# Causal mask of a second attention layer: from TensorE to VectorE and GpSimd

### What does this kernel compute?

```python
q, k, v = split_heads(x @ w_q), split_heads(x @ w_k), split_heads(x @ w_v)
scores = jnp.einsum('bhqd,bhkd->bhqk', q, k) * scale          # b=1, h=16, q=k=1024, d=16
scores = jnp.where(jnp.tril(jnp.ones((s, s), dtype=bool)), scores, -jnp.inf)
probs = jax.nn.softmax(scores, axis=-1)
attn = jnp.einsum('bhqk,bhkd->bhqd', probs, v).transpose(0, 2, 1, 3).reshape(b, s, 256)
return attn @ w_o
```

### What was edited?

The mask matmuls of both passes are gone. In the first pass the piece that holds the diagonal is no longer reduced by `tensor_reduce`, but by `tensor_tensor_reduce`, which adds a bfloat16 mask of 512 columns (zeros, and the triangle in the last 128) and takes the minimum in one instruction, and writes the masked scores to a scratch tile. In the second pass the exponentials of a diagonal block are taken unmasked, and after the fourth head of a quad one GpSimd `affine_select` writes zero above the diagonal in all four heads' slots (4x128 columns); eight of the twelve quads of a group are diagonal. Their weighing moves two units later in TensorE's order, and waits for the select.

```diff
+        LATE = 2
+        DIAGONALS = [n for n, (j, c) in enumerate(QUADS) if is_diagonal(j, c)]
+        WEIGH_AT = [n * HG + HG - 1 + (LATE if n in DIAGONALS else 0) for n in range(NQ)]
...
+            def keep_causal(g, quad):
+                first = g * NU + quad * HG
+                pool.wait_ge(b_e, first + HG)
+                slots = pt1[:, first % PT1_RING:first % PT1_RING + HG, 0:P]
+                pool.affine_select(out=slots, in_=slots, compare_op=ALU.is_ge, fill=0.0, base=0,
+                                   pattern=[[0, HG], [1, P]], channel_multiplier=-1).then_inc(b_m, 1)
...
-            def minimum(dst, ready, width, bank):
+            def minimum(entry, ready, bank):
+                n, c = entry
+                width = key_chunks(n // HG)[c][1]
                 dve.wait_ge(a_sc, ready)
-                dve.tensor_reduce(dst, ps[:, bank:bank + -(-width // BANK), :].rearrange("p b n -> p (b n)")[:, 0:width],
-                                  AX_X, ALU.min).then_inc(a_min, 1)
+                if c < len(key_chunks(n // HG)) - 1:
+                    dve.tensor_reduce(low[:, c, n:n + 1], ps[:, bank, 0:width], AX_X, ALU.min).then_inc(a_min, 1)
+                else:
+                    if ready > HG:
+                        dve.wait_ge(a_min, ready - HG)
+                    dve.tensor_tensor_reduce(masked[:, ready % HG, 0:width], ps[:, bank, 0:width], wide_mask[:, BANK - width:BANK],
+                                             1.0, BIG, ALU.add, ALU.min, low[:, c, n:n + 1]).then_inc(a_min, 1)
...
-                last = c == len(key_chunks(i)) - 1
-                ins = mm(ps[:, bank, 0:m], qs[0:KS, h, i * P:(i + 1) * P], ks[0:KS, h, k0:k0 + m], True, not last)
-                if last:
-                    ins = mm(ps[:, bank, m - P:m], identb[:], maskb[:], False, True)
-                return ins
+                return mm(ps[:, bank, 0:m], qs[0:KS, h, i * P:(i + 1) * P], ks[0:KS, h, k0:k0 + m], True, True)
...
-                diagonal = q0 == j * P
-                ins = mm(ps[:, n % AHEAD, 0:q1 - q0], ks[:, g * HG + h, j * P:(j + 1) * P],
-                         qs[:, g * HG + h, q0:q1], True, not diagonal)
-                if diagonal:
-                    ins = mm(ps[:, n % AHEAD, 0:P], identb[:], maskt[:], False, True)
-                ins.then_inc(b_s, 1)
+                mm(ps[:, n % AHEAD, 0:q1 - q0], ks[:, g * HG + h, j * P:(j + 1) * P],
+                   qs[:, g * HG + h, q0:q1], True, True).then_inc(b_s, 1)
...
+                if quad in DIAGONALS:
+                    pe.wait_ge(b_m, g * len(DIAGONALS) + DIAGONALS.index(quad) + 1)
...
-                    if u % HG == HG - 1:
-                        weigh(g, u // HG)
+                    for group_, quad in weighs_at(g, u):
+                        weigh(group_, quad)
+            for group_, quad in weighs_at(G1, 0) + weighs_at(G1, 1):
+                weigh(group_, quad)
```

More of the change, by code:

```diff
@@ L215, in two_layers @@
         xh = keep.tile("xh", [P, KT, T], F32R)
+        xl_at = keep.at
         xl = keep.tile("xl", [P, KT, T], F32R)
+        masked = Region(xl_at).tile("masked", [P, HG, BANK], F32)
         ident = keep.tile("ident", [P, P], F32)
@@ L219, in two_layers @@
         maskb = keep.tile("maskb", [P, P], BF16)
-        maskt = keep.tile("maskt", [P, P], BF16)
+        wide_mask = keep.tile("wide_mask", [P, BANK], BF16)
         stats = keep.tile("stats", [P, TT, 6], F32)
@@ L372, in two_layers @@
         b_s, b_e, b_v, b_o, b_att = (sem("b_" + n) for n in ("s", "e", "v", "o", "att"))
+        b_m = sem("b_m")
         s_vz, s_vg, s_ones = sem("s_vz"), sem("s_vg"), sem("s_ones")
@@ L422, in two_layers, with is_diagonal, weighs_at @@
         AHEAD = 3
+        LATE = 2
         OT_AFTER = (HALF_DONE[0] + 1) * HG + 3
+        def is_diagonal(j, c):
+            return j * P >= c * BANK
+        DIAGONALS = [n for n, (j, c) in enumerate(QUADS) if is_diagonal(j, c)]
+        WEIGH_AT = [n * HG + HG - 1 + (LATE if n in DIAGONALS else 0) for n in range(NQ)]
+        def weighs_at(g, u):
+            before = [(g - 1, n) for n in range(NQ) if g > 0 and WEIGH_AT[n] == NU + u]
+            return before + [(g, n) for n in range(NQ) if WEIGH_AT[n] == u]
         def query_cols(j, c):
@@ L627, in _ @@
             pool.memset(maskb[:], 0.0).then_inc(s_pool, 1)
-            pool.memset(maskt[:], 0.0).then_inc(s_pool, 1)
+            pool.memset(wide_mask[:], 0.0).then_inc(s_pool, 1)
             pool.iota(iota_i[:], [[0, TT], [1, E]], base=0, channel_multiplier=0).then_inc(s_pool, 1)
@@ L635, in _ @@
                                pattern=[[-1, P]], channel_multiplier=1).then_inc(s_const, 1)
-            pool.affine_select(out=maskt[:], in_=maskt[:], compare_op=ALU.is_ge, fill=BIG, base=0,
-                               pattern=[[1, P]], channel_multiplier=-1).then_inc(s_const, 1)
+            pool.affine_select(out=wide_mask[:, BANK - P:BANK], in_=wide_mask[:, BANK - P:BANK],
+                               compare_op=ALU.is_ge, fill=BIG, base=0,
+                               pattern=[[-1, P]], channel_multiplier=1).then_inc(s_const, 1)
             pool.memset(w0[:], 0.0).then_inc(s_pool, 1)
@@ L740, in _, with group_values @@
             pool.wait_ge(p1_h, len(CHUNKS1))
-            for g in range(G1):
+            def group_values(g):
                 if g >= 2:
@@ L747, in _ @@
                                  ).then_inc(s_vg, 1)
+            def keep_causal(g, quad):
[4 more added lines that the diff above has]
+                                   pattern=[[0, HG], [1, P]], channel_multiplier=-1).then_inc(b_m, 1)
+            for g in range(PAIR):
+                group_values(g)
+            for g in range(G1):
+                for k, quad in enumerate(DIAGONALS):
+                    keep_causal(g, quad)
+                    if k == 1 and PAIR <= g + 1 < G1:
+                        group_values(g + 1)
         @block.scalar
@@ L1193, in _ @@
             dve.tensor_tensor(comb[:], by_expert(6), by_expert(3), ALU.mult).then_inc(s_comb, 1)
-            def minimum(dst, ready, width, bank):
+            def minimum(entry, ready, bank):
+                n, c = entry
+                width = key_chunks(n // HG)[c][1]
                 dve.wait_ge(a_sc, ready)
-                dve.tensor_reduce(dst, ps[:, bank:bank + -(-width // BANK), :].rearrange("p b n -> p (b n)")[:, 0:width],
-                                  AX_X, ALU.min).then_inc(a_min, 1)
+                if c < len(key_chunks(n // HG)) - 1:
[5 more added lines that the diff above has]
+                                             1.0, BIG, ALU.add, ALU.min, low[:, c, n:n + 1]).then_inc(a_min, 1)
             def first_group_minimum(k):
-                n, c = PASS[k]
-                minimum(low[:, c, n:n + 1], k + 1, key_chunks(n // HG)[c][1], first_bank(k))
+                minimum(PASS[k], k + 1, first_bank(k))
             def minima_parts(g):
@@ L1301, in _ @@
                     _, g, n, c = t
-                    minimum(low[:, c, n:n + 1], turn_count(t), key_chunks(n // HG)[c][1], turn_bank(t))
+                    minimum((n, c), turn_count(t), turn_bank(t))
                     if (n, c) == PASS[-1]:
@@ L1338, in transpose_input @@
                     ins.then_inc(s_xt, 1)
-            pe.wait_ge(s_const, 4)
+            pe.wait_ge(s_const, 3)
             for n in range(WARM):
```

### What does the profiler show before the change?

The page is one execution under the profiler, slowest core; times in us unless marked ns, Lnnn a source line. Parts: engine busy times, 40 slices in busy tenths (PEclk is TensorE's granted clock), DMA queues, the critical chain, the costliest instruction groups (busy, mean ns, idle before and its releaser), DMA issues. The chain is left out here.

```text
span 768.6 us, 11962 instructions
## 1 busy us (share of the span) xinstructions
PE 711.6 (93%) x4458; PEld 516.5 (67%) x4462; DVE 590.8 (77%) x1110; ACT 393.6 (51%) x819; POOL 163.7 (21%) x179
## 2 busy tenths in 40 slices
PE   5999999899999899998999789989987889999997
PEld 2788878788888788787888668777624343434334
DVE  7579998889998789988899973765486967677603
ACT  1465455455543654555555442635452545666673
POOL 8004310352202143103311028243100000000000
PEclk8999999999999999999999999999999999999999
DMA  6000010100000100000000008006990000000001
GB/s 209 28 32 1 1 35 2 58 2 1 8 28 3 57 2 1 1 1 1 1 1 1 1 14 208 1 1 136 207 151 1 0 2 1 3 2 1 3 1 55
DMA packets 10921, 24.24 MB, mean 32 GB/s; under 512 B 1720, under 2 KB 3768, under 8 KB 10736
## 3 DMA queue, kind: packets, MB, share of 16 engines
q1 hardware_dynamic: 10400, 21.09, 11.1%
q0 software_dynamic: 464, 2.38, 1.5%
HBM read 21.56 MB, written 4.19 MB: 34 GB/s over the span
## 5 line engine op out<-in xcount | busy, mean ns | idle before, releaser
L827 ACT ACTIVATE pth<-ps 128x512 fp32r<-128x512 f32 x144 | 82.9, 597 | 89.0 <-PE ps L1434 68.2
L813 ACT ACTIVATE prob<-ps,nmin 128x128 f32<-128x128 f32 (+7 forms) x128 | 94.1, 743 | 47.2 <-DVE nmin L1062 46.6
L1198 DVE TENSOR_REDUCE low<-ps 128x1 f32<-128x512 f32 (+3 forms) x192 | 94.7, 550 | 24.9 <-PE ps L1321 24.5
L936 ACT ACTIVATE pt<-ps 128x512 f32<-128x512 f32 (+3 forms) x192 | 85.6, 494 | 54.3 <-PE ps L1321 53.1
L1021 DVE SCALAR_TENSOR_TENSOR w<-hit,lut_sb,w 128x576 f32<-128x576 bf16 x128 | 110.3, 862 | 1.5
L1073 DVE TENSOR_TENSOR ptl<-ps,pth 128x512 fp32r<-128x512 f32 x144 | 95.7, 683 | 15.2 <-ACT pth L827 15.1
L1062 DVE TENSOR_REDUCE nmin<-ps 128x1 f32<-128x640 f32 (+6 forms) x88 | 88.9, 1020 | 10.1 <-PE ps L1321 9.9
L673 POOL CAST oh<-on 128x512 fp32r<-128x512 f32 x32 | 27.8, 869 | 319.3 <-DVE on L1082 319.3
L1434 PE MATMUL ps<-ident,prob 128*128 128x128 f32 x576 | 81.8, 274 | 2.5 <-DVE ptl L1073 2.3
L1434 PEld LDWEIGHTS ps<-ident,prob 128*128 128x128 f32 x576 | 66.1, 140 | 14.4 <-DVE ptl L1073 6.8
L1321 PE MATMUL ps<-pth,vh 128*128 128x512 f32 x144 | 64.2, 446 | 3.9 <-DVE ptl L1073 2.4
(11 more groups left out here) (225 smaller groups left out, 1582.1 us busy)
## 6 DMA issues: line engine op xcount, KB each, us to landing
qs<-scratch SPq DMA_DIRECT2D x24, 128.0 KB, 10.1
ks<-scratch SPq DMA_DIRECT2D x24, 128.0 KB, 12.3
wq_st<-wqk SPq DMA_DIRECT2D x4, 640.0 KB, 4.1
idx_st<-idx SPq DMA_DIRECT2D x4, 576.0 KB, 4.6
wo_st<-wo SPq DMA_DIRECT2D x4, 512.0 KB, 3.4
acc<-x SPq DMA_DIRECT2D x2, 512.0 KB, 4.6
w_st<-w SPq DMA_DIRECT2D x1, 1024.0 KB, 5.5
out<-acc SPq DMA_DIRECT2D x4, 256.0 KB, 2.2
```

The source lines that it names most:

```text
L813: ins = act.activation(probabilities(i, h), unit_scores(i, h0)[:, k, :, :], ACT.Exp, scale=-1.0, bias=nmin[:, i % 2, h:h + 1], accum_out=s ...
L827: act.activation(pth[:, b % PT_RING, :], src, ACT.Copy).then_inc(tr_h, 1)
L936: act.activation(pt1[:, n % PT1_RING, 0:q1 - q0], ps[:, n % AHEAD, 0:q1 - q0], ACT.Exp, scale=-1.0).then_inc(b_e, 1)
L1198: dve.tensor_reduce(dst, ps[:, bank:bank + -(-width // BANK), :].rearrange("p b n -> p (b n)")[:, 0:width], AX_X, ALU.min).then_inc(a_min, 1)
```

### How long did it take before?

| | before |
|---|---|
| median of three runs | 775.28 us |
| profiled execution, its time | 770.52 us |
| its span | 768.6 us |
| PE busy | 711.6 us (93%) |
| DVE busy | 590.8 us (77%) |
| ACT busy | 393.6 us (51%) |
| POOL busy | 163.7 us (21%) |
| mask matmuls beside both passes | x236 in the page's group, mean 229 ns |

### What was expected?

It took TensorE to bound the part where the change acts, with VectorE close behind. Gains of 7 us in three groups and 1 us beside the experts, less 1 us at the end, gave 768 us; range 758 to 784 us.

### Faster or slower?

Change in run time: +0.99%.

The changed kernel took 783.77 us (median of five runs, 780.34 to 784.39) against 775.28 us for the kernel before beside it: ratio 1.0099, 95% interval 1.0054 to 1.0144. (The ratios that come with an interval are estimated from the single runs, and are not the quotient of the two medians, which would be 1.0110 here.) It is slower by about 1%, although TensorE has 256 matmuls fewer to do.

The account below looks back on a forecast made before the run.

Parts of the forecast that it names:

- TensorE leads, VectorE is close behind: Where the change acts, a group of heads takes 36.5 us, with TensorE busy 34.1 us and VectorE 26.3 us.
- 256 mask matmuls at 0.055 us: On TensorE, removing 64 in each group wins 3.5 us a group, 10.6 us in three; beside the experts 1 us.
- The fused add and minimum on VectorE: In the first pass, the fused form takes the plain 684 ns plus up to 50 ns, 1 to 1.5 us a group.
- The other way out that was feared: Fused minimum at half rate, VectorE pacing both passes: 805 us; slower by over 2% had chance 0.17 in all.
- The GpSimd select: In the second pass, a select of 512 columns takes 0.9 us on idle GpSimd, within two units of about 0.76 us.
- The end: At the kernel's end the last select lies bare and loses 1 us.
- All additions together: First-pass fused minima give back 1 to 1.5 us a group; the last select loses 1 us at the end.
- A full group of heads: After what the fused minima give back, each group gains about 2 to 2.5 us, 7 us in three.
- Net at an even clock: Whole kernel: 7 us gained in three groups, 1 us beside the experts, 1 us lost at the end; 7 us gained.

### Why was the prediction wrong?

**The main cause.** The changed kernel spends about 58 us of each run with TensorE granted 1.2 GHz and not 2.4 (mean granted clock 0.963). The kernel before spent 22 to 31 us so, by the medians of its runs in two other sets of runs. Over 102 runs of all kernels each such us made a run 0.39 us longer. At an even clock the change gains 2.1 us (761.6 against 763.7 us, the times less 0.39 us for each us at 1.2 GHz). No clock is on record for the runs of the kernel before beside the changed one; its 775.28 us and the 763.7 us give about 30 us at 1.2 GHz. The difference of 28 us costs 11 us, less 2.1 gained is 9, and 8.5 us were lost. As those 30 us come from the time, this sum had to come out near. The two profiled executions are a check without it: 48 us at 1.2 GHz in the changed kernel and 17 in the kernel before, so 12 us lost by the clock, less 2.1 gained is 10 us, and they took 780.34 and 770.52 us, 9.8 us apart.

That the clock is a cause and not a sign was shown by work that does nothing. The changed kernel with one group of four matmuls put back ahead of a wait stood at 1.0047 times the kernel before (interval 1.0018 to 1.0077). With 53 matmuls of 512 columns added in TensorE's long waits, which nobody reads, it stood at 0.9985 (interval 0.9957 to 1.0013), with the mean clock up from 0.975 to 0.987. The two were timed in different sets of runs, on different chips, each beside the kernel before.

The Trainium skill, page "TensorE: Matmul & The Clock Gate", section "HAM oscillation — how this bites in real kernels", describes this pattern for longer waits, for a DMA: a kernel whose TensorE waits once in each tile starts every next tile at the lower clock. The trace agrees in the pattern, with waits of 2.09 us: behind the wait for the minima the clock was 0.50 for 3 to 7 us in each of three groups. That section prices a stretch at the lower clock at half its length; the runs here show 0.39, which decides.

Where the falls come from. Of the 31 us more at 1.2 GHz in the changed kernel's profiled execution, 17 lie behind three waits for the split minima, 7 at the start of the second pass and 7 beside the experts of the second layer's MLP.

- Late weighing, behind the waits for the minima. Delaying a diagonal quad by two units moved 0.8 us of matmuls from ahead of TensorE's wait for the split minima to behind it, and the idle time grew from 1.32 to 2.09 us. With those matmuls alone put back ahead, the wait was 1.31 us and the falls in those three places were gone. The surplus of time at 1.2 GHz over the kernel before went from about 28 to 17 us in the median, and the ratio from 1.0099 to 1.0047; these ratios are from different sets of runs and their intervals overlap (1.0054 to 1.0144 and 1.0018 to 1.0077), so how much this place is worth is uncertain. Filler in that wait did nearly the same (1.0062).
- Start of the second pass. TensorE waits 1.50 us for the rows of the first group, before and after. The clock fell behind it for 3 to 7 us in the changed kernel and in every experiment but the one with filler there; it did not fall in the kernel before. Why is open.
- Beside the experts. With the first pass alone changed there were 38 us at 1.2 GHz against 22 for the kernel before in the same set, with one stretch of 16 us at 0.50 beside the experts. With the second pass alone changed, and so the plain minimum, there were 28 against 31 us. That speaks for the fused minimum as the larger part of the 17 us that are left, but does not show it: in the profiled execution with the plain minimum the clock was down beside the experts for 10 us too, as in the changed kernel. Putting the mask matmuls back as zeros brought the time at 1.2 GHz to 35 us (four runs), so that fewer matmuls are a part of the cause is not excluded. Why the clock falls there is open: at the first such wait the idle time was 1.42 us with the first pass alone changed and 1.30 us before, but also 1.30 us with the plain minimum, where it fell.

**Step by step.**
- "TensorE leads, VectorE is close behind": right, but the sum took TensorE's pace at 2.4 GHz as given and put a change of the clock at nothing. This is the step that failed: the clock cost about 11 us. The profile before had a clock of 0.97 beside the experts, with a fall at 611 to 614 us at a wait of 1.68 us, and so was a hint.
- 256 mask matmuls at 0.055 us, of which 11.6 us were to be gained: too much. Put back as zeros they cost 7.8 us at an even clock, 0.03 us each; that a part of them filled waits is likely, but was not shown. The price of one where TensorE does not wait is sound: the timeline before shows starts 0.05 to 0.06 us apart. The Trainium skill, page "TensorE: Matmul & The Clock Gate", section "Wait — 56ns, not 53.3ns?", has 55.6 ns from start to start for 128 columns at 2.4 GHz, and the trace agrees.
- The fused add and minimum on VectorE, up to 50 ns more than the plain one: right in kind, and the cost was smaller. It took 684 ns, like the plain one; the accumulator read of 82 ns mostly overlaps. The other way out that was feared, a fused form at half the rate and 805 us, did not come.
- The GpSimd select, 0.9 us by estimate: 0.63 us measured, and TensorE's matmuls and weight loads waited for it 1.8 us in all.
- The end, 1 us lost to the last select: 1.6 us, from the last rows to the end (45.7 us with the quad weighed ahead of the wait and the clock up, 44.1 before). TensorE's wait for the last select was 1.09 us in the changed kernel and is likely the largest part.
- All additions together: 3 to 4.5 us given back in three groups and 1 us at the end were forecast, 5.7 us measured. A full group of heads gained 0.3 to 0.8 us in that same kernel with the clock up (36.3 and 35.6 us against 36.6 and 36.4), not 2 to 2.5.
- Net at an even clock: 2.1 us gained, not 7; then 11 us lost to the clock. That the range, up to 784 us, just held 783.77 us is luck: it had no term for the clock, and the direction was wrong.

### What carries over to other kernels?

Before taking small matmuls away from a TensorE that is nearly but not fully busy, list its longest waits (here 1.3 to 2.1 us) and look at the granted clock behind each, in single us. A reordering that makes such a wait longer can cost more than the work it saves (here 17 us at 1.2 GHz behind three such waits, 6.6 us at 0.39 each), so keep ready work ahead of the wait. Profile more than one execution before a fall is put down to a place: they vary from run to run. When runs of one kernel scatter by 1%, plot time against mean granted clock first: at 0.39 us for each us at 1.2 GHz it explained the scatter here down to 0.2 to 0.6 us, and it made gains of 2 us readable.

### What was not expected of the hardware?

- Useless matmuls made a kernel faster: with 53 of them it stood at 0.9985 and not at 1.0047 times the kernel before, at a direct cost of 2.6 us, worked out at an even clock.
- The idle time alone does not decide. Behind the wait for the minima the clock fell in three of three groups of the changed kernel (2.09 us idle), in one of three with the mask matmuls of the first pass in place (2.01 us) and in one of three with zeros in both (1.92 us). In the five kernels where that wait was 1.3 to 1.4 us or was filled, it fell in none of fifteen. Each count is from one execution.
- The falls vary from run to run of one program: the kernel before ran from 770.41 us at a mean clock of 0.989 to 780.63 us at 0.973 in one set of 25 runs.
- On VectorE the fused add and minimum from PSUM, which also writes 512 columns to SBUF, costs no more than the plain minimum: 684 and 685 ns.
